# The causal mask of the row maxima moved into spare contraction rows, with identity products in the opening

## What was changed

The masking product and its tile go. qst and kst get 128 rows. Rows 99 to 127 hold factors (powers of 2^25) whose product is at most zero where the key is not after the query and very negative where it is. The diagonal 128 columns of a score are computed over all 128 rows, the columns before them over 96. Rows 96 to 98 of qst must be zero at that time, so each stack gets a thirteenth DMA of zeros. GpSimd makes the factors, and VectorE copies them into the four stack tiles. The opening list gets 36 identity products ahead of the first "nm" and two after nearly each of the following items, eight more score items of group 0 stand there instead of in "first", and GpSimd's two memsets of kst go.

```diff
-WARM = (75, 30, 40, 0)
+WARM = (75, 30, 40, 36, 2)
-        ("scores", 0, 1): (-13, 9, 8, 13),
+        ("scores", 0, 1): (-4, 9, 8, 13),
-    ("X", "norm1", 0), ("kones", 0), ("X", "norm", 0), ...
+    ("X", "norm1", 0), ("factors",), ("X", "norm", 0), ...
-    ("X", "norm", 1), ("lo", "xT", 0, 1), ("warm", 1), ("qk", 0, 0, 0), ...
+    ("X", "norm", 1), ("lo", "xT", 0, 1), ("spread",), ("warm", 1), ("qk", 0, 0, 0), ...
-    ("split", 4, 0), ("nm", 4, 0), ("gsum", 0), ("gsum", 1), ("s0", 0), ("s0", 1), ("s0", 2), ("gsum", 2),
-    ("s0", 3), ("v", 3), ("s0", 4), ("s0", 5), ("s0", 6), ("s0", 7), ("s0", 8), ("vcopy", 0),
-    ("vcopy", 1), ("vcopy", 2), ("warm", 3), ("gamma",),
+    ("warm", 3), ("split", 4, 0), ("nm", 4, 0), ("gsum", 0), ("gsum", 1), ("s0", 0), ("s0", 1), ("s0", 2), ("gsum", 2),
+    ("s0", 3), ("v", 3), ("s0", 4), ("vcopy", 0), ("warm", 4), ("s0", 5), ("warm", 4), ("s0", 6), ("warm", 4), ("s0", 7),
+    ("vcopy", 1), ("warm", 4), ("s0", 8), ("gamma",), ("warm", 4), ("s0", 9), ("vcopy", 2), ("warm", 4), ("s0", 10),
+    ("warm", 4), ("s0", 11), ("warm", 4), ("s0", 12), ("warm", 4), ("s0", 13), ("warm", 4), ("s0", 14), ("warm", 4),
+    ("s0", 15), ("warm", 4), ("s0", 16),
...
+            if n == PARTS:
+                eng.wait_ge(factors_spread, 4)
+                eng.dma_start(qst[slot][ROW_MAX:ROWS, c, :, :], zeros).then_inc(done, 16)
+                return
...
+            def make_factors():
+                first = STEP * (ROWS - ROW_MAX)
+                pool.wait_ge(ln_sems["shift"]["x"], 1)
+                nc.gpsimd.memset(factors[ROW_MAX:P, :], 0.0).then_inc(factors_made, 1)
+                nc.gpsimd.memset(query_factors, 0.0).then_inc(factors_made, 1)
+                selects = [(query_factors, ALU.is_ge, 1.0, 0)]
+                for n in range(STEP):
+                    selects.append((key_factors, ALU.not_equal, -2.0 ** (FAR * (n + 1)), -n))
+                    if n < STEP - 1:
+                        selects.append((query_factors, ALU.not_equal, 2.0 ** (-FAR * (n + 1)), -n))
+                for n, (tile, compare, fill, base) in enumerate(selects):
+                    pool.wait_ge(factors_made, 2 + n)
+                    nc.gpsimd.affine_select(out=tile, in_=tile, compare_op=compare, fill=fill, base=base + first,
+                                            pattern=[[1, P]], channel_multiplier=-STEP).then_inc(factors_made, 1)
...
+                    elif kind == "spread":
+                        dve.wait_ge(factors_made, N_FACTORS)
+                        for tiles, src in ((kst, key_factors), (qst, query_factors)):
+                            for tile in tiles:
+                                dst = tile[ROW_MAX:P].rearrange("p a b -> p (a b)") if tiles is kst else tile[ROW_MAX:P].rearrange("p c a b -> p (c a b)")
+                                dst = dst.rearrange("p (n f) -> p n f", f=P)
+                                nc.vector.tensor_copy(dst, src.unsqueeze(1).to_broadcast([P - ROW_MAX, dst.shape[1], P])).then_inc(factors_spread, 1)
...
-                        diagonal = k0 + w == (i + 1) * P
+                        whole = w - P if k0 + w == (i + 1) * P else w
                         for n, j in enumerate(js):
-                            mm = nc.tensor.matmul(bank[:, n * w:(n + 1) * w], qst[g % 2][0:ROW_MAX, i // CT, j, P * (i % CT):P * (i % CT + 1)],
-                                                  kst[g % 2][0:ROW_MAX, j, k0:k0 + w], start=True, stop=not diagonal)
-                            if diagonal:
-                                mm = nc.tensor.matmul(bank[:, (n + 1) * w - P:(n + 1) * w], ident_bf[:, :], mask_bf[:, :], start=False, stop=True)
+                            for rows, x0, x1 in ((ROW_MAX, 0, whole), (P, whole, w)):
+                                if x0 < x1:
+                                    mm = nc.tensor.matmul(bank[:, n * w + x0:n * w + x1], qst[g % 2][0:rows, i // CT, j, P * (i % CT):P * (i % CT + 1)],
+                                                          kst[g % 2][0:rows, j, k0 + x0:k0 + x1], start=True, stop=True)
```

More of the change, by code:

```diff
@@ L47 @@
 ROUND = 1.5 * 2.0 ** 23
-MASKED = -1e30
 ROW_MAX, ROWS = 96, 99
-TWO_MINUS_ONES = float(np.array([0xBF80BF80], np.uint32).view(np.float32)[0])
+STEP, FAR = 5, 25
 HI, MID, LO = range(3)
 PAIRS = ((LO, HI), (MID, MID), (HI, LO), (MID, HI), (HI, HI), (HI, MID))
-STACKS = 2 * len(PAIRS)
+PARTS = 2 * len(PAIRS)
+STACKS = PARTS + 1
 CHUNK_STEPS = (4, 8)
@@ L489, in transformer_block @@
         ident_bf = sb("ident_bf", [P, P], BF16)
-        mask_bf = sb("mask_bf", [P, P], BF16)
+        factors = sb("factors", [P, P], BF16)
         half_neg = sb("half_neg", [P, CT], F32)
@@ L520, in transformer_block @@
         v = sb("v", [P, TT, HEADS, HD + 2], F32)
-        qst = [sb(f"qst{i}", [ROWS, CH, GROUP, BANK], BF16) for i in range(2)]
-        kst = [sb(f"kst{i}", [ROWS, GROUP, T], BF16) for i in range(2)]
+        qst = [sb(f"qst{i}", [P, CH, GROUP, BANK], BF16) for i in range(2)]
+        kst = [sb(f"kst{i}", [P, GROUP, T], BF16) for i in range(2)]
         pm = sb("pm", [P, 2, TT, GROUP], F32)
@@ L535, in transformer_block @@
         ones = aT_lo[:, 0, 0:P].bitcast(F32)
+        key_factors = factors[ROW_MAX:P, :]
+        query_factors = oT[ROW_MAX:P, 0, 0:P // 2].bitcast(BF16)
+        zeros = factors[0:3 * GROUP * CT, :]
         y = sb("y", [P, TT, D], F32)
@@ L571, in transformer_block @@
         const_dve = sem("const_dve")
+        factors_made = sem("factors_made")
+        factors_spread = sem("factors_spread")
         wqkv_split = [sem(f"wqkv_split{part}") for part in range(3)]
@@ L625, in transformer_block @@
         QK_LOADS, QKV_LOADS, FFN_LOADS = 16 * DK, 16 * (2 * DK + 7), 16 * 5
-        N_CONST, N_CONST_DVE = 7, 2
+        N_CONST, N_CONST_DVE, N_FACTORS = 6, 2, 2 * STEP + 3
         raw_qkv = vst[:, 0:6, :].rearrange("p (k f) d -> p k (f d)", k=DK)
@@ L893, in work @@
                     load_weights()
-                    sp.wait_ge(const_pool, N_CONST + 1)
                     stack(seg, NG, 0, 0, HW_STACKS)
                     stack(seg, NG, 1, 0, HW_STACKS_1)
-                    sp.wait_ge(const_pool, N_CONST + 2)
                     stack_max(seg, NG, 0)
@@ L914, in _ @@
             nc.gpsimd.memset(ones[:, :], 1.0).then_inc(const_pool, 1)
-            nc.gpsimd.memset(mask_bf[:, :], 0.0).then_inc(const_pool, 1)
             nc.gpsimd.memset(half_neg[:, :], -0.5).then_inc(const_pool, 1)
+            nc.gpsimd.memset(zeros, 0.0).then_inc(const_pool, 1)
             nc.gpsimd.memset(neg_round[:, :], -ROUND).then_inc(const_pool, 1)
@@ L924, in _ @@
                                     pattern=[[1, P]], channel_multiplier=-1).then_inc(const_pool, 1)
-            nc.gpsimd.affine_select(out=mask_bf[:, :], in_=mask_bf[:, :], compare_op=ALU.is_ge, fill=MASKED, base=0,
-                                    pattern=[[-1, P]], channel_multiplier=1).then_inc(const_pool, 1)
+            def make_factors():
[12 more added lines that the diff above has]
+                                            pattern=[[1, P]], channel_multiplier=-STEP).then_inc(factors_made, 1)
+                pool.wait_ge(factors_made, 2 + len(selects))
+                nc.gpsimd.affine_select(out=key_factors, in_=key_factors, compare_op=ALU.is_ge, fill=-1.0, base=ROW_MAX - ROWS,
+                                        pattern=[[0, P]], channel_multiplier=1).then_inc(factors_made, 1)
+                assert 3 + len(selects) == N_FACTORS
+                pool.wait_ge(factors_made, N_FACTORS)
             def work(seg):
@@ L934, in work @@
                         load_bias(pool, 0, bias_loaded)
-                    elif kind == "kones":
-                        nc.gpsimd.memset(kst[key[0]][:, :, :].bitcast(F32), TWO_MINUS_ONES).then_inc(const_pool, 1)
+                    elif kind == "factors":
+                        make_factors()
                     elif kind == "stack":
@@ L941, in work @@
                         wait_ql(pool, seg, c)
-                        for n in range((HW_STACKS, HW_STACKS_1)[c], STACKS):
+                        for n in range((HW_STACKS, HW_STACKS_1)[c], PARTS):
                             stack_part(pool, 0, c, n, pool_stacked[c])
@@ L1318, in work @@
                             pe.wait_ge(max_stacked, seg.ib * (NG * CH * 16) + (CH * g + c + 1) * 16)
-                        nc.tensor.matmul(bank[:, off:BANK], kst[g % 2][:, j, P * kt:P * (kt + 1)],
-                                         qst[g % 2][:, c, j, off:BANK], start=True, stop=True).then_inc(a_full, 1)
+                        nc.tensor.matmul(bank[:, off:BANK], kst[g % 2][0:ROWS, j, P * kt:P * (kt + 1)],
+                                         qst[g % 2][0:ROWS, c, j, off:BANK], start=True, stop=True).then_inc(a_full, 1)
                     elif kind == "pv":
@@ L1345, in work @@
                                 pe.wait_ge(const_dve, N_CONST_DVE)
+                                pe.wait_ge(factors_spread, 4)
```

(12 more changed lines are left out.)

## The program it belongs to

```python
def attn(x, W_qkv, b_qkv, W_out, b_out):
    qkv = (x @ W_qkv + b_qkv).reshape(B, T, 3, H, Hd)
    q, k, v = (qkv[:, :, i].transpose(0, 2, 1, 3) for i in range(3))
    attn = jnp.einsum('bhqd,bhkd->bhqk', q, k) / np.sqrt(Hd)
    attn = jnp.where(jnp.tril(jnp.ones((T, T), dtype=bool)), attn, -jnp.inf)
    out = jnp.einsum('bhqk,bhkd->bhqd', jax.nn.softmax(attn, axis=-1), v)
    return out.transpose(0, 2, 1, 3).reshape(B, T, D) @ W_out + b_out

def quantize(W):
    return jnp.clip(jnp.round(W / (jnp.mean(jnp.abs(W)) + 1e-5)), -1.0, 1.0)

def ffn(x, W1, b1, W2, b2):
    h = jax.nn.relu(jnp.einsum('bsd,fd->bsf', x, quantize(W1)) + b1)
    return jnp.einsum('bsf,df->bsd', h, quantize(W2)) + b2

x = x + layernorm(attn(layernorm(x), W_qkv, b_qkv, W_out, b_out))
x = x + layernorm(ffn(layernorm(x), W1, b1, W2, b2))
```

## The kernel as it stood

| what | before |
|---|---|
| median of three runs | 432.14 us |
| the profiled execution: time, span | 430.13 us, 428.5 us |
| PE busy | 390.0 us, 91% |
| DVE busy | 326.9 us, 76% (18.52 of 20 us from 80 to 100 us) |
| ACT busy; POOL busy | 269.0 us; 172.2 us |
| mask products, line 1356 | 256, the last starts at 343.6 us; 3% of the chain that ended last |
| maxima, DVE line 1127 | 256 reductions in ring_d, mean 654 ns |
| granted TensorE clock, 34 to 46 us | 0.72 |
| POOL | idle 5.68 us before its instruction at 15.69 us |

### Its profile

How to read it: one execution, slowest core, us unless ns; L and a number is a source line. 1 busy time by engine, 2 the same in 40 slices (tenths; PEclk the granted TensorE clock), 3 DMA queues, 4 the chain that set the end, 5 groups by cost and what they waited for, 6 DMA issues and landing times.

```text
span 428.5 us, 10876 instructions; the slowest of 8 cores (426.5 to 428.5 us)
## 1 busy us (share of the span) xinstructions
PE 390.0 (91%) x2947; PEld 232.4 (54%) x2947; DVE 326.9 (76%) x705; ACT 269.0 (63%) x586; POOL 172.2 (40%) x260
## 2 busy tenths in 40 slices
PE   6786799999999999999998899999999998887991
PEld 6672445443456564544663355656676662276991
DVE  2577888899898767898889988897887865567663
ACT  2561057776875786786667766855765758648861
POOL 6471214467875613302213614014444135514242
PEclk9997879999999999999999989999999999999997
DMA  6952450021111002103500111023201000100011
GB/s 175 234 110 61 126 124 3 0 89 65 45 56 49 7 26 82 47 19 96 137 3 1 59 56 38 3 70 112 71 2 51 2 2 2 50 2 0 3 50 49
DMA packets 27112, 23.32 MB, mean 54 GB/s; under 512 B 5760, under 2 KB 26688, under 8 KB 27056
## 3 DMA queue, kind: packets, MB, share of 16 engines
q1 hardware_dynamic: 26704, 22.17, 17.9%
q0 software_dynamic: 352, 0.46, 0.5%
HBM read 7.74 MB, written 2.10 MB: 23 GB/s over the span
## 4 chain that ended last, share of the span: by engine, by line
PE 73%; DVE 9%; issue 6%; POOL 4%; ACT 3%; DMA 3%; SPq 1%; ACTq 0%; DVEq 0%; POOLq 0%
PE acc L1335 15%; PE ring_a L1319 14%; PE ring_d L1353 14%; PE ring_a L1449 6%; PE facc L1464 5%; PE ring_d L1279 4%; PE ring_d L1411 3%; PE ring_d L1356 3%; PE facc L1353 3%; PE ring_d L1395 2%; DVE stats L1249 2%; DMA bqk_col<-L_attn_b_qkv 2%; DVE pm L1127 2%; PE ring_d L1370 2%; POOL rstd L983 1%
## 5 line engine op out<-in xcount | busy, mean ns | idle before, releaser
L1042 ACT ACTIVATE probs<-ring_a 128x512 f32<-128x512 f32 (+3 forms) x384 | 170.8, 493 | 89.1 <-PE ring_a L1319 86.9
L1127 DVE TENSOR_REDUCE pm<-ring_d 128x1 f32<-128x512 f32 (+3 forms) x256 | 158.3, 654 | 19.8 <-PE ring_d L1356 11.7
L1319 PE MATMUL ring_a<-qst,kst 99*128 99x512 bf16 (+3 forms) x384 | 120.1, 331 | 3.2 <-ACT probs L1042 2.5
L1353 PE MATMUL ring_d<-kst,qst 96*128 96x512 bf16 (+3 forms) x327 | 99.3, 335 | 5.8 <-DVE pm L1127 3.0
L969 POOL TENSOR_SCALAR_AFFINE_SELECT probs<-probs 128x512 f32<-128x512 f32 x64 | 42.4, 663 | 104.5 <-ACT probs L1042 104.4
L1335 PE MATMUL acc<-probs,v 128*17 128x512 f32 (+3 forms) x768 | 80.9, 494 | 0.1
L1319 PEld LDWEIGHTS ring_a<-qst,kst 99*128 99x128 bf16 x384 | 36.0, 99 | 49.2 <-issue 33.3
L1353 PEld LDWEIGHTS ring_d<-kst,qst 96*128 96x128 bf16 x327 | 32.0, 98 | 47.3 <-issue 38.6
L1356 PE MATMUL ring_d<-mask_bf,ident_bf 128*128 128x128 bf16 x222 | 43.4, 222 | 0.0
L1127 DVE TENSOR_REDUCE pm<-facc 128x1 f32<-128x512 f32 (+3 forms) x48 | 31.4, 655 | 7.1 <-PE facc L1356 4.3
L1464 PE MATMUL facc<-w2T,h_hi 128*128 128x256 f32 x128 | 30.5, 320 | 3.5 <-DVE h_lo L685 2.9
(11 more groups left out here) (173 smaller groups left out, 619.2 us busy)
## 6 DMA issues: line engine op xcount, KB each, us to landing
qst<-qc SPq DMA_DIRECT2D x93, 64.0 KB, 2.6
kst<-kc SPq DMA_DIRECT2D x92, 64.0 KB, 2.6
xin<-x SPq DMA_DIRECT2D x4, 512.0 KB, 5.2
xin<-x SPq DMA_DIRECT2D x2, 1024.0 KB, 7.1
out<-y SPq DMA_DIRECT2D x3, 512.0 KB, 3.0
y<-L_ffn_W SPq DMA_DIRECT2D x1, 1024.0 KB, 9.0
vst<-L_attn_W_qkv SPq DMA_DIRECT2D x6, 128.0 KB, 5.8
hat_y<-L_ffn_W SPq DMA_DIRECT2D x1, 512.0 KB, 9.8
```

Source lines behind the costliest of these rows:

```text
L1042: nc.scalar.activation(probs[seg.step(g, s) % PT][:, j, off:BANK], bank[:, off:BANK], ACT.Exp, scale=SCALE).then_inc(a_taken, 1)
L1127: nc.vector.tensor_reduce(pm[:, k0 // BANK, i, js[0]:js[-1] + 1], bank[:, 0:w * len(js)].rearrange("p (j w) -> p j w", w=w), AX_X, ALU.max ...
L1319: nc.tensor.matmul(bank[:, off:BANK], kst[g % 2][:, j, P * kt:P * (kt + 1)], qst[g % 2][:, c, j, off:BANK], start=True, stop=True).then_in ...
L1353: mm = nc.tensor.matmul(bank[:, n * w:(n + 1) * w], qst[g % 2][0:ROW_MAX, i // CT, j, P * (i % CT):P * (i % CT + 1)], kst[g % 2][0:ROW_MAX ...
```

## Measured

Faster: a run takes 0.64% less time than it did.

The changed kernel takes 428.59 us (median of 12 runs) against 432.08 us before, a ratio of 0.9936 with a 95% interval of 0.9917 to 0.9956. By the medians it is faster by 3.5 us, where 7.3 us had been forecast; the ratio alone says 2.8 us (1.9 to 3.6). Run again beside the last experiments it took 428.03 us, ratio 0.9913 (0.9880 to 0.9945). In a few executions of some kernels the four cores of one die ran at a lower clock and took 446 to 463 us; the medians include these, the ratios do not.

A forecast was written before the change was run, and what follows sets the result against it. It took TensorE to bound 60 to 345 us and VectorE's maxima the opening: 432.1 - 9.3 (masks) + 2.5 (copies) - 1.5 (identity products) = 423.8, plus 1 us for waits, 424.8 us; range 419.5 to 431.0.

The forecast's parts named there:

- the extra transfer of zeros per stack is hidden: Stacks of q: the added DMA of zeros for each stack was said to be hidden, with no time in the sum.
- the masks come to 12.5 us on TensorE, worth three quarters, less 1 us for new waits (8.3 us): TensorE, 60 to 345 us: 225 mask products removed, about 12.5 us, three quarters counted (9.3 us), 1 us added for waits.
- the copies cost about 2.5 us in the opening: Opening, VectorE: four factor copies guessed at 5 us against 3.17 us idle, about 2, perhaps 3 us; 2.5 in the sum.
- the identity products give 1.5 us back: Opening, chiefly the v product and around 55 us: they keep up the clock where it was 0.76, 1.5 us back.
- The stated way to the other side: Copies run at the memset's rate, opening 12 us longer, only 8 us of masks back: about 436 us; chance of slower 0.12.

The follow-up runs named there:

- the last experiments: Changed kernel with 13 waits fewer in SyncE's list, 428.16 us; kernel without mask products but with zeros, a wait added ahead of each DMA of zeros, 424.99 us.

## Afterwards

### Why the prediction was right in its direction and wrong in its size

The forecast was 424.8 us, 7.3 us faster. The kernel takes 428.6 us, 3.5 us faster. That is inside the range given (419.5 to 431.0), but a little under half of the forecast gain.

**The main cause of the outcome** is that the mask products do come off TensorE's time, and that the machinery which replaces them gives half of it back. With the mask products left out and nothing put in their place the kernel took 424.9 us, 7.65 us faster than before. The changed kernel, which leaves out the same products, takes 428.6 us. The difference of 3.7 us is the price of the replacement: an opening made late by VectorE's copies of the factors, partly bought back by the identity products (added to TensorE's list only to keep its clock up), and a DMA of zeros for nearly every stack of q.

**The step that failed: that the extra transfer of zeros per stack is hidden, put at nothing.** With the zeros left out the changed kernel took 426.4 us, 2.2 us less than the changed kernel and 1.6 us less than its repeat (428.0 us); in the mean of all cores it is 1.5 us. In the trace of the slowest core TensorE waited 1.6 us for zeros and 2.1 us for the maxima that share the queue, where it waited for no DMA between 60 and 345 us before; as the mean of eight cores its waits for transfers are 2.3 us, and 0.2 us without the zeros. The forecast gave no reason for taking them as hidden. It is not a fixed price: added to the kernel that merely leaves out the masks, the same transfers cost nothing measurable (424.1 us). Why they are late in the changed kernel stays open. Issues of SyncE, which starts these transfers, that take 1.0 to 2.1 us instead of 0.59 stood right ahead of zeros 12 times on its eight cores, and twice where the zeros were merely added to the kernel without masks; taking 13 waits out of SyncE's list hardly moved them, and the time stayed (428.2 us). The clock does not explain it: over all executions the mean granted clock is 0.974 without the zeros, and 0.976 and 0.974 in the two sets with them.

**That the masks come to 12.5 us on TensorE, worth three quarters, less 1 us for new waits (8.3 us): near in size, 0.65 us too much, and in part by luck.** The removal alone gave 7.65 us. Where TensorE never waits, a unit shrank by about the product's distance of 0.06 us. The 12.5 us themselves were a slip: 225 times 0.06 us is 13.5 us, and the distance from a mask product to the next start is 0.058 to 0.059 us on all cores, which gives 13.1 us. The forecast took a quarter off for VectorE, and 1 us for waits elsewhere. Two marks that all kernels share bound the stretch: ScalarE's 9th exponential, near 60 us, and its 345th, near 345 us. With the products left out TensorE's idle time between them grew by 3.1 us in the trace (5.9 to 9.0, mean of eight cores), 2 us of it for VectorE's maxima. That leaves 10 us, and 6.9 us were gained in that stretch. The rest of the loss lies in time that the profile shows as busy: a product shows 0.22 us and advances TensorE by 0.06 us, so each wait can hide a part of itself behind the product before it. That this is the whole rest is an argument and not shown. With each maximum taken over half of its columns, before and after the change, the change gained 5.3 us in that stretch against 5.1 us with whole ones, but there the waits for transfers grew to 3.6 us in VectorE's place.

**That the copies cost about 2.5 us in the opening: right.** They were guessed at 5 us and took 6.2 us on the slowest core, 5.05 us on three others. The first instruction behind them (the first remainder of q) starts 2.3 us later than before (2.2 us in the medians of the cores). Without the identity products, the changed kernel reached its 9th exponential 2.3 us later than before. The kernel without masks was 0.8 us early there, but it was so already at this first instruction (20.0 against 20.8 us), ahead of any mask product, so that this is no price of the copies.

The Trainium skill, page "VectorE: DVE Perf Modes", section "What auto-detection actually checks", says that a copy of 16-bit data within SBUF takes the engine's 4x mode if its shape allows. The trace agrees with a fast mode for the copies into kst: 4096 elements in 1.2 us, 3.4 per ns, where the memset of 512 took 0.48 us, 1.1 per ns.

**That the identity products give 1.5 us back: near, 2.0 us.** Without them the kernel took 430.6 us, 2.0 us more, and the granted clock from 30 to 60 us was 0.78 instead of 0.90. What the forecast did not name is that the mask products had kept the clock up too: with them left out and nothing in their place, it was 0.72 to 0.76 from 24 to 60 us on the eight cores, against 0.76 to 0.86 before.

The terms as measured: 7.65 us for the masks, less 2.3 for the copies, less 2.2 for the zeros, plus 2.0 for the identity products, is 5.15 us; 3.5 us were measured. Of the 3.8 us that the forecast had too much, the zeros are 1.5 to 2.2 us and the masks 0.65 us, against 0.7 us that it had too little in the other two. Some 1.6 us are in no term. Half of that can be the 0.8 us by which the kernel without masks was ahead before its first mask product; the rest is open.

The stated way to the other side, copies at the rate of a memset (given as 15.5 us, 15.4 by the row), did not come about.

### What to carry to other kernels

Price a removal together with all that replaces it, and ask of every small transfer that is added who will wait for it once the busiest engine is faster; "no wait in the old trace" says little about the new one. Of the 13.1 us freed on an engine that showed 98% busy, 7.65 us came back here: 3.1 us became visible waits, and the rest was lost in time that the profile shows as busy. Leaving a suspect out of the changed kernel, and adding it to one without the rest of the change, can give different answers, as the zeros did (2.2 and 0 us): try it both ways before giving it a price. And look whether an edit moved what it was to move: here 13 waits less left the slow issues where they were.

### What the runs showed of the hardware

- Copies on VectorE and work on GpSimd slowed each other. The two copies into kst took 1.21 and 1.26 us, the two equal ones into qst 1.63 and 2.30 us. GpSimd worked beside both pairs, and its instructions took 0.99, 1.60 and 2.07 us, where the same ones took 0.20, 0.61 and 1.30 us before:

```profile
17.09 0.20 POOL L986 TENSOR_TENSOR shift<-negmean,rstd 128x4 f32<-128x4 f32 x1
17.23 0.61 POOL L734 CAST wqkv_hi<-vst 128x512 fp32r<-128x512 f32 x1
17.99 1.30 POOL L737 TENSOR_TENSOR wqkv_lo<-vst,wqkv_hi 128x512 fp32r<-128x512 f32 x1
```

  The Trainium skill, page "Advanced Engine Details and Errata", section "Mode Summary", states that VectorE's second SBUF port is shared with GpSimd and that the two-port modes and GpSimd block each other. These rows agree.
- SyncE's DMA issues to the stacks take 0.59 us, but in all kernels looked at 3 to 12 of about 165 on a core took 1.0 to 2.1 us. Within a program they fall on nearly the same DMAs on all cores. What causes them was not tried.
- From 225 to 260 us the granted clock of the changed kernel was 0.90 on one core, 0.95 on five and 1.00 on two, in one execution. On core 0 TensorE was busy 2.2 of the 4 us from 246 to 250, waiting for VectorE's maxima, and the clock from 250 to 254 us was 0.62. The core at 0.90 and one at 1.00 both ended after 422.3 us, so this alone does not order the cores.
- Products that seem to cost nothing can hold the clock: with the mask products left out of the opening (31 on core 0), where VectorE sets the pace, the granted clock from 24 to 60 us fell to 0.72 to 0.76.
